# The fourth layer's expert network, computed densely or by tokens sorted into tiles of one expert

**Profiler page.** The page is one execution under the profiler, slowest core; times in us unless marked ns, Lnnn a source line. Parts: engine busy times, 40 slices in busy tenths (PEclk is TensorE's granted clock), DMA queues, the critical chain, the costliest instruction groups (busy, mean ns, idle before and its releaser), DMA issues. The chain is left out here.

```text
span 1284.9 us, 17012 instructions
## 1 busy us (share of the span) xinstructions
PE 1202.6 (94%) x5972; PEld 845.4 (66%) x5972; DVE 924.0 (72%) x1822; ACT 661.0 (51%) x1514; POOL 520.9 (41%) x423
## 2 busy tenths in 40 slices
PE   7989999999989999999899997999999988599998
PEld 2455656565557767433468884999999963268877
DVE  7967677676767997972543434899999999963355
ACT  3267777767655545544344434544444447352344
POOL 1068676666612321630064331555555530415520
PEclk9999999999999999999889999999999999899999
DMA  2132221221011101400444523011111000011112
GB/s 99 29 83 59 50 58 52 57 50 29 23 43 33 46 21 49 156 1 1 174 134 150 182 93 119 17 34 38 39 41 34 13 1 33 1 52 56 42 29 66
DMA packets 31939, 73.42 MB, mean 57 GB/s; under 512 B 5442, under 2 KB 15171, under 8 KB 29296
## 3 DMA queue, kind: packets, MB, share of 16 engines
q1 hardware_dynamic: 29280, 67.44, 17.1%
q0 software_dynamic: 1536, 3.86, 1.0%
q10 hardware_dynamic: 1040, 1.05, 0.2%
HBM read 55.89 MB, written 6.29 MB: 48 GB/s over the span
## 5 line engine op out<-in xcount | busy, mean ns | idle before, releaser
L186 POOL TENSOR_TENSOR sums<-scans 128x512 f32<-128x512 f32 x56 | 75.5, 1348 | 302.2 <-DVE scans L169 198.5
L593 POOL TENSOR_TENSOR probs<-probs,stats 128x512 f32<-128x512 f32 x64 | 83.9, 1310 | 103.7 <-DVE stats L765 103.7
L655 ACT ACTIVATE probs<-ps_s,stats 128x256 f32<-128x256 f32 (+1 forms) x256 | 104.3, 426 | 28.4 <-DVE stats L759 28.2
L203 DVE RECIPROCAL sums<-sums 128x256 f32<-128x256 f32 x56 | 97.4, 1740 | 21.5 <-POOL sums L191 21.5
L759 DVE CUSTOM_DVE_ANT_0 ps_s<-ps_s,mask 128x256 f32<-128x256 f32 (+1 forms) x256 | 83.2, 385 | 23.4 <-PE ps_s L891 23.1
L191 POOL TENSOR_TENSOR sums<-sums,terms 128x512 f32<-128x512 f32 x56 | 76.0, 1357 | 4.4
L2135 PE MATMUL K_ps_kvp<-K_wqkv_hi,K_xin_hi 128*128 128x256 f32 x256 | 74.8, 292 | 0.0
L1085 POOL TENSOR_TENSOR L3hid<-L3hid,L3sig 128x1024 f32<-128x1024 f32 x17 | 46.1, 2717 | 68.1 <-DVE L3hid L1193 37.8
L867 PE MATMUL ps_p<-xin,wkvq 128*128 128x512 f32 x144 | 70.1, 610 | 3.7 <-ACT qraw L644 1.8
L662 ACT ACTIVATE probT<-ps_t 128x768 f32<-128x768 f32 x64 | 52.2, 816 | 39.2 <-PE ps_t L902 39.2
L2135 PE MATMUL K_ps_kvp<-K_wqkv_lo,K_xin_hi 128*128 128x256 f32 x256 | 72.3, 283 | 0.0
(11 more groups left out here) (422 smaller groups left out, 3535.3 us busy)
## 6 DMA issues: line engine op xcount, KB each, us to landing
E_fc<-l_fc_dram SPq DMA_DIRECT2D x16, 1024.0 KB, 7.3
qswap<-qraw SPq DMA_DIRECT2D x60, 128.0 KB, 2.3
ahead<-l_wqkv_dram SPq DMA_DIRECT2D x16, 384.0 KB, 3.3
L3wgu<-L_w_dram SPq DMA_DIRECT2D x17, 256.0 KB, 2.6
L0wgu<-L_w_dram SPq DMA_DIRECT2D x14, 256.0 KB, 2.6
L3wdn<-L_w_dram SPq DMA_DIRECT2D x17, 128.0 KB, 2.0
wkvq<-w_l0a_dram SPq DMA_DIRECT2D x4, 512.0 KB, 4.2
wo<-w_l0a_dram SPq DMA_DIRECT2D x4, 512.0 KB, 3.7
```

What stands on the lines that cost most here:

```text
L186: pstep.mark(pool.tensor_tensor(sums[:, k, :, :], scans[:, k, :, 0, :], scans[:, k, :, 1, :], ALU.add))
L203: dstep.mark(dve.reciprocal(den, den))
L593: pool.tensor_tensor(p1, p1, rs[:, 0:2].unsqueeze(2).to_broadcast([P, 2, T]), ALU.mult)
L655: ins = act.activation(dst[:, i % 2, :], src[:, i % 2, :], ACT.Exp, bias=stats[:, g % 4, 4 + i:5 + i], scale=-1.0, accum_out=stats[:, g % ...
```

**Old kernel.**

- time, median of 3 runs: 1283.92 us (1282.8 to 1284.55)
- span of the profiled execution: 1284.9 us
- TensorE matmul busy: 1202.6 us (94%)
- TensorE weight load busy: 845.4 us (66%)
- VectorE busy: 924.0 us (72%)
- ScalarE busy: 661.0 us (51%)
- GpSimd busy: 520.9 us (41%)
- last stage, first instruction to the end of the span: 1129.2 to 1284.9 us

**Reference program.**

```python
def _L3_ffn_ref(hidden_states, gate_w, w_gate, w_up, w_down, sw_gate, sw_up, sw_down, shared_gate_w):
    x = hidden_states
    logits = jnp.einsum('bsh,eh->bse', x, gate_w)
    probs = jax.nn.softmax(logits, axis=-1)
    top_w, top_i = jax.lax.top_k(probs, K)                  # K = 2
    top_w = top_w / jnp.sum(top_w, axis=-1, keepdims=True)
    onehot = jax.nn.one_hot(top_i, E, dtype=x.dtype)        # E = 8
    combine = jnp.einsum('bsk,bske->bse', top_w, onehot)
    g = jnp.einsum('bsh,ehi->besi', x, w_gate)
    u = jnp.einsum('bsh,ehi->besi', x, w_up)
    h = jax.nn.silu(g) * u
    expert_out = jnp.einsum('besi,eih->besh', h, w_down)
    moe_out = jnp.einsum('besh,bse->bsh', expert_out, combine)
    sh = jax.nn.silu(x @ sw_gate) * (x @ sw_up)
    shared_out = sh @ sw_down
    shared_gate = jax.nn.sigmoid(x @ shared_gate_w)
    return moe_out + shared_out * shared_gate
```

**Change tried.** The last stage becomes `stage_routed`. The shared expert stays as it was, in 6 chunks. For the 8 experts, the 2,048 pairs of token and choice are sorted by expert on the chip into 23 tiles of 128 rows, each of one expert (an expert's last tile may be partly empty). For each tile GpSimd gathers 128 token rows by indirect DMA, TensorE turns them, multiplies them with the expert's gate and up weights (6 matmuls of 352 columns), turns the result and multiplies it with the down weights (6 matmuls of 256 columns), and GpSimd scatters the 128 rows to DRAM. Which expert's weights a tile uses is loaded into a register of TensorE. All 8 experts' weights are split into high and low parts in SBUF before the first tile. At the end the rows of both choices are read back, weighed, added, turned and added to the output. Four of the shared expert's twelve half chunks are put between tiles, its down products after the last tile. Semaphores of earlier stages are cleared and freed before three of the later stages, and three experts' weights are loaded in the stage before. The core of the diff:

```diff
+    def stage_routed(l, name):
...
+        ET, JW = 2 * NT // P + NE - 1, 24
+        GU, DN = CH * 2 * EH, 2 * C
+        PER = GU + DN
+        RING = 4
+        EARLY_CH = 4
+        EXTRA = {3: (4, 0), 8: (4, 1), 13: (5, 0), 18: (5, 1)}
...
+            xin_hi, xin_lo = sb("xin_hi", [P, CH, NT], F32R), sb("xin_lo", [P, CH, NT], F32R)
+            hid_hi, hid_lo = xin_hi, xin_lo
+            we_hi, we_lo = sb("we_hi", [P, NE * PER], F32R), sb("we_lo", [P, NE * PER], F32R)
...
+            ps_x, ps_e, ps_h, ps_o = ps_y[:, 0, 0, :], ps_y[:, 0, 1, :], ps_y[:, 1, 0, :], ps_y[:, 1, 1, :]
+            routed = ps_g, ps_u
...
+                def load_expert(e):
+                    sp.wait_ge(s["we_lo"], e - 2)
+                    sp.dma_start(wraw[e % 3], io[name + "_we"][e]).then_inc(ld_we[e % 3], 16)
...
+                for n in range(RING):
+                    sp.wait_ge(s[f"placed{n}"], 16 * len(range(n, ET, RING)))
+                for q in range(4):
+                    for k in range(2):
+                        first = k * NT + 2 * q * P
+                        sp.dma_start(rows[k][:, 2 * q:2 * q + 2, :],
+                                     chosen_dram[first:first + 2 * P, :].rearrange("(a p) d -> p a d", p=P)) \
+                            .then_inc(s[f"back{q}"], 16)
...
+                def expert_low(e):
+                    pool.wait_ge(s["we_hi"], e + 1)
+                    own = slice(e * PER, (e + 1) * PER)
+                    pool.tensor_tensor(we_lo[:, own], wraw[e % 3], we_hi[:, own], ALU.subtract).then_inc(s["we_lo"], 1)
+
+                def gather(j):
+                    need(pool, s["xt_done"], j - RING + 1)
+                    pool.indirect_dma_start(out=xrows[:, j % RING, :], out_offset=None, in_=tok_dram,
+                                            in_offset=bass.IndirectOffsetOnAxis(ap=tokeni[:, j:j + 1], axis=0),
+                                            bounds_check=NT - 1, oob_is_err=False).then_inc(s[f"gathered{j % RING}"], 16)
+
+                def place(j):
+                    pool.wait_ge(s["eo_ready"], j + 1)
+                    pool.indirect_dma_start(out=chosen_dram, out_offset=bass.IndirectOffsetOnAxis(ap=sloti[:, j:j + 1], axis=0),
+                                            in_=eo[:, j % RING, :], in_offset=None,
+                                            bounds_check=2 * NT - 1, oob_is_err=False).then_inc(s[f"placed{j % RING}"], 16)
+
+                pool.memset(h[:, :, EH:C], 0.0).then_inc(s["cleared"], 1)
+                for e in range(NE):
+                    expert_low(e)
+                pool.wait_ge(s["tok_stored"], 16)
+                pool.wait_ge(s["tokeni_ready"], 1)
+                for j in range(RING):
+                    gather(j)
+                pool.wait_ge(s["sloti_ready"], 1)
+                for n in range(ET):
+                    if n + RING < ET:
+                        gather(n + RING)
+                    if n >= 2:
+                        place(n - 2)
+                place(ET - 2)
+                place(ET - 1)
...
+                def expert_high(e):
+                    act.wait_ge(ld_we[e % 3], 16 * (e // 3) + 16)
+                    act.activation(we_hi[:, e * PER:(e + 1) * PER], wraw[e % 3], ACT.Identity).then_inc(s["we_hi"], 1)
...
+                def tile_high(j):
+                    act.wait_ge(s["xt_done"], j + 1)
+                    need(act, s["egu_done"], j - 1)
+                    act.activation(xt_hi[:, j % 2, :], ps_x[:, 0:C], ACT.Identity).then_inc(s["xt_hi"], 1)
+
+                def tile_silu(j):
+                    act.wait_ge(s["egu_done"], j + 1)
+                    need(act, s["ht_done"], j - 1)
+                    act.activation(h[:, j % 2, 0:EH], ps_e[:, 0:EH], ACT.Silu).then_inc(s["esilu_done"], 1)
+
+                def inner_high(j):
+                    act.wait_ge(s["ht_done"], j + 1)
+                    need(act, s["eo_done"], j - 1)
...
+                expert_high(1)
+                expert_high(2)
+                silu(0, 0)
+                expert_high(3)
+                silu(0, 1)
+                gu_split(2)
+                expert_high(4)
+                silu(1, 0)
+                act.wait_ge(s["wide_done"], 1)
+                act.activation(rowsb[:, :], ps_y[:, 0, :, :].rearrange("p a t -> p (a t)"), ACT.Identity) \
+                    .then_inc(s["rows_ready"], 1)
+                expert_high(5)
+                silu(1, 1)
+                gu_split(3)
+                silu(2, 0)
+                expert_high(6)
+                silu(2, 1)
+                gu_split(4)
+                silu(3, 0)
+                expert_high(7)
+                silu(3, 1)
+                gu_split(5)
+                tile_high(0)
+                tile_high(1)
+                act.wait_ge(s["cleared"], 1)
+                for n in range(ET + 1):
+                    if n < ET:
+                        tile_silu(n)
+                    if n + 2 < ET:
+                        tile_high(n + 2)
+                    if n >= 1:
+                        inner_high(n - 1)
+                    if n in EXTRA:
+                        silu(*EXTRA[n])
+                    if n == 20:
+                        dn_split(0)
+                    if n == 22:
+                        dn_split(1)
...
+                def tile_product(j):
+                    dve.wait_ge(s["esilu_done"], j + 1)
+                    x = h[:, j % 2, 0:EH]
+                    dve.tensor_tensor(x, x, ps_e[:, EH:2 * EH], ALU.mult).then_inc(s["eprod_ready"], 1)
+
+                def inner_low(j):
+                    k = j % 2
+                    dve.wait_ge(s["ht_hi"], j + 1)
+                    dve.tensor_tensor(ht_lo[:, k, :], ps_h[:, 0:C], ht_hi[:, k, :], ALU.subtract).then_inc(s["ht_lo"], 1)
...
+                def tile_out(j):
+                    dve.wait_ge(s["eo_done"], j + 1)
+                    need(dve, s[f"placed{j % RING}"], 16 * (j // RING))
+                    dve.tensor_copy(eo[:, j % RING, :], ps_o[:, 0:C]).then_inc(s["eo_ready"], 1)
...
+                for i in range(16):
+                    need(dve, s["table_done"], i - 7)
+                    dve.tensor_scalar(same[:, i % 8, :], offset, slot[:, 2, i:i + 1], None, ALU.is_equal).then_inc(s["same_ready"], 1)
+                    if i == 7:
+                        product(1, 0)
+                        gu_split(2)
+                        product(1, 1)
...
+                for n in range(ET + 2):
+                    if n < ET:
+                        tile_product(n)
+                    if n + 2 < ET:
+                        tile_low(n + 2)
+                    if n >= 2:
+                        tile_out(n - 2)
+                    if 1 <= n <= ET:
+                        inner_low(n - 1)
+                    if n in EXTRA:
+                        product(*EXTRA[n])
+                    if n in (1, 4, 6, 9, 11, 19):
+                        weigh((1, 4, 6, 9, 11, 19).index(n))
+                    if n == 21:
+                        dn_split(0)
+                    if n == 23:
...
+                def turn_rows(j):
+                    pe.wait_ge(s[f"gathered{j % RING}"], 16 * (j // RING) + 16)
+                    need(pe, s["xt_lo"], j)
+                    for k in range(CH):
+                        ins = pe.transpose(ps_x[:, k * P:(k + 1) * P], xrows[:, j % RING, k * P:(k + 1) * P], ident[:, :])
+                    ins.then_inc(s["xt_done"], 1)
+
+                def expert_gate_up(j):
+                    pe.wait_ge(s["xt_lo"], j + 1)
+                    need(pe, s["eprod_ready"], j)
+                    for k in range(CH):
+                        c = slice(k * P, (k + 1) * P)
+                        for m, (x, w) in enumerate(((xt_hi, we_hi), (xt_lo, we_hi), (xt_hi, we_lo))):
+                            ins = pe.matmul(ps_e[:, 0:2 * EH], x[:, j % 2, c], w[:, ds(of_tile[j] * PER + k * 2 * EH, 2 * EH)],
+                                            start=(k + m == 0), stop=(k == CH - 1 and m == 2))
+                    ins.then_inc(s["egu_done"], 1)
+
+                def turn_inner(j):
+                    pe.wait_ge(s["eprod_ready"], j + 1)
+                    need(pe, s["ht_lo"], j)
+                    for k in range(2):
+                        ins = pe.transpose(ps_h[:, k * P:(k + 1) * P], h[:, j % 2, k * P:(k + 1) * P], ident[:, :])
+                    ins.then_inc(s["ht_done"], 1)
+
+                def expert_down(j):
+                    pe.wait_ge(s["ht_lo"], j + 1)
+                    need(pe, s["eo_ready"], j)
+                    for k in range(2):
+                        c = slice(k * P, (k + 1) * P)
+                        for m, (x, w) in enumerate(((ht_hi, we_hi), (ht_lo, we_hi), (ht_hi, we_lo))):
+                            ins = pe.matmul(ps_o[:, 0:C], x[:, j % 2, c],
+                                            w[:, ds(of_tile[j] * PER + GU + k * C, C)],
```

(75 more changed lines are left out.)

316 lines of the change are left out of this document (added).

**After the run.** The edit cost 0.96% of the run time.

The changed kernel took 1297.98 us (median of 4 runs, 1295.27 to 1298.62) against 1284.24 us of the kernel before on the same chip. The ratio is 1.0096, 95% interval 1.008 to 1.0113: slower by about 12 us (0.0096 × 1284), and 1 us outside the range of the prediction.

A forecast was written before the change was run, and what follows sets the result against it. TensorE was taken to bound the last stage, with GpSimd close in the tiles. First tile at 1172, plus 78 us of tile loop and 24 us of tail, gave 1274 us, 11 us under before; range 1254 to 1297.

The forecast's parts named there:

- What goes away: Dense expert matmuls of the last stage: about 388 at 0.227 us, 88 us of TensorE work removed.
- The tile loop: Expert tiles: 23 at 2.9 us, 67 us, plus 11 us for shared half chunks between them, 78 us.
- feared register load: In each tile, the register load with twelve register-addressed matmuls, priced by no row, could stall TensorE: 3.9 us a tile.
- The start: Ahead of the tiles: sort and eight GpSimd splits at about 3.2 us; stage start at 1129, first tile at 1172.
- The tail: Behind the tiles: six down chunks take 16 us, but scatters, rows read back and last weights make it 24 us.
- Semaphores cleared in earlier stages: Clearing semaphores before three stages: 1 us in all.
- The strongest way to slower: In the tiles, register loads and address arithmetic stall TensorE, the clock falls: 3.9 us a tile, end at 1297; slower 0.27.

The follow-up runs named there:

- the five variants: Changed kernel with splits 6 and 7 earlier (1.0075), subtracts of 8 columns (0.9991), both (0.9964), one load moved (1.0054), or subtracts in four pieces (1.0094).

**Why the prediction was wrong.**

The prediction put the end at 1274 us, 11 us under the kernel before; the kernel took 1298 and was slower. The change slowed the kernel because the first expert tile starts too late. It removes about 90 us of dense matmuls, but the first tile's matmul came 61.5 us after the stage's first router matmul. The main cause is the subtracts on GpSimd that make the low parts of the experts' weights: with them cut to 8 columns and nothing else in the order changed, the kernel took 0.9991 of the time before (interval 0.9977 to 1.0005) where the change as made took 1.0096. With the ScalarE splits of the last two experts moved forward as well, it took 0.9964. Both kernels leave the low parts of the expert weights out of the result; no run here makes them at a lower cost.

**What goes away: right in kind, about 3 us low.** The prediction took 388 matmuls at 0.227 us off TensorE, 88 us. The traces count 600 high and low matmuls of 512 columns before and 216 after, 384 × 0.227 = 87 us. The first dense down chunk, which the prediction counted as four more, stands in the trace as 8 records 0.43 us apart, 3.4 us in place of 0.9. The shared chunks left run at the same pace at full clock.

**The tile loop: right in size, in part by luck.** It forecast 2.9 us a tile and 11 us for four shared half chunks, 78 us, GpSimd's gathers and scatters (2.6 us a tile) being close to the bound; measured 78.2. But the same loop took 73.8 to 78.8 us in the five variants, at a mean granted clock of 0.98 to 0.91. In the kernel after, its first 8 us ran at half clock behind the wait for the first gathered rows, and a wait of 2.4 us for a gather was followed by half clock again (0.50 from 1219.2 to 1221.2 us); the forecast had priced neither. Its feared register load took 0.3 us a tile and hardly shows in the chain of waits, and the register-addressed matmuls ran at the pace of their columns (six of 352 in 0.97 us, six of 256 in 0.71).

**The start: the step that failed.** The prediction said: "From the stage's start at 1129 I put the first tile at 1172". That is 40.6 us after the router's first matmul in the kernel before; measured were 61.5. The term was mis-sized by 20.9 us. It priced the eight subtracts (3.2 us each, 2.8 measured) and TensorE's work as durations of engines that do not touch each other, and gave no price to the sort's operations. With the subtracts cut and the two splits moved forward the first tile came after 44.8 us, so these two account for 16.7 of the 20.9 us.

- VectorE was held by GpSimd. Four steps of the sort that take 0.17 to 0.29 us when nothing is in the way took 2.3 to 2.7 us beside subtracts of 2.8 us. With the subtracts cut to 8 columns, the stretch from the counting of the tiles to the comparisons that build the sort's table fell from 11.6 to 4.4 us. The Trainium skill, "SBUF — State Buffer", "Who interferes with whom", says that "A DVE instruction with two SBUF inputs contends with a GpSimd instruction that reads SBUF"; "Summary: rules for kernel authors" on the same page of the Trainium skill adds that the second to issue fully blocks. The traces agree: a scan and a tensor_tensor with both inputs in SBUF waited, a reduce (0.22 us) and an operation with one input in PSUM (0.29 us) beside the same subtracts did not. "Who interferes with whom" in the Trainium skill also counts tensor_scalar in its two-port modes among those that contend; one with a single input of 24 columns took 2.3 us here beside a subtract, and 0.18 without, though no trace shows which mode it ran in.
- The wait was passed on. TensorE's third shared chunk waits for a VectorE split that stands behind the sort; it idled 10.4 us, and the chunk then began at half clock (matmuls 0.43 us apart, 0.23 at full). ScalarE's split of expert 6 stood behind that chunk's silu, expert 7's behind the next, and GpSimd's gathers behind both subtracts: 9.4 us between token numbers and first gather. The prediction saw the eight splits in GpSimd's list but not what each waits for in ScalarE's. Moving those two splits forward alone took 2.7 us off the kernel, which the intervals do not separate from nothing: their subtracts then held the sort, and the first tile came 2.4 us earlier.
- The stage began at half clock. The kernel before has two matmuls whose products nobody reads ahead of the router; the changed stage has none, TensorE was idle for 4.0 us there, the granted clock was 0.50 behind it against 1.00, and the router's matmuls took 7.0 us against 3.7. None of the runs put them back; by its size, 3.3 us, it is most of the 4.2 us between 44.8 and 40.6.

Cutting each subtract into four pieces changed nothing in the kernel's time (1.0094): short operations were held for 0.77 us and no longer 2.7, but more of them were.

**The tail: mis-sized by 4.9 us.** Forecast 24 us, measured 28.9. The down weights of the fifth shared chunk were asked for behind eight reads of rows and landed 5.7 us later; TensorE waited 4.6 us and did that chunk at half clock. With the weights asked for four reads earlier the tail took 27.0 us. The kernel took 5.4 us less (ratio 1.0054), but only 1.9 of them show in the tail. What the other 3 us of the tail are is open.

**Semaphores cleared in earlier stages: not visible.** The prediction put them at 1 us. The stage began 3.7 us earlier than before, but this varied by up to 4.3 us among kernels with the same earlier stages, so nothing is read from it.

The sum closes: 1274 + 20.9 + 0.2 + 4.9 − 3.7 = 1296.3 us, the span. The strongest way to slower that the prediction named, register loads and a 3.9 us tile, gave nearly the right time by the wrong mechanism, and that is luck. Its half-clock stretches did occur, but behind other waits: for the router, for VectorE and for gathered rows.

**What to carry to other kernels.**

Before work is put on GpSimd "beside" a chain of small VectorE operations, list which of these read two SBUF operands and charge each with the rest of the GpSimd instruction under way; here cutting that instruction up did not help and leaving most of its work out did; moving two of them forward alone gained little, as they then held other operations. Where a new stage begins with a serial preparation, follow each in-order list back by name until no wait is left: here four lists handed one stall around the circle. Where a stage is written anew, look for what the old one had only to keep TensorE busy: the two unread matmuls ahead of the router were lost here. And a large saving in matmuls is only worth what the path to the first of the new ones leaves of it.

**What the runs showed of the hardware.**

GpSimd's indirect DMAs are held too. In the kernel after, an ordinary gather or scatter takes 1.0 us; all five that started during a VectorE product of 128x1024 with both inputs in SBUF took 1.8 to 1.9. Two of them:

```profile
1206.68 1.22 DVE L1627 TENSOR_TENSOR mod<-mod,L3rowsb 128x1024 f32<-128x1024 f32 x1
...
1206.97 1.83 POOL L1478 DMA_INDIRECT chosen_out_scratch<-L3eo,L3sloti  x1 [2.04 <-DVE L3eo L1657]
...
1211.58 1.22 DVE L1627 TENSOR_TENSOR mod<-mod,L3rowsb 128x1024 f32<-128x1024 f32 x1
...
1211.75 1.94 POOL L1472 DMA_INDIRECT mod<-token_scratch,L3tokeni  x1 [0.30 <-issue]
```

The product kept its 1.22 us; the later one of the two waited. The second of these gathers is the one for whose rows TensorE then waited 2.4 us; how much of that wait is the hold, no run shows.

Weights addressed by a register cost TensorE nothing that the chain of waits of the kernel after shows once the loop is under way (start us, us, what; six matmuls of 352 columns, then six of 256, at full clock):

```profile
1203.77 0.97 PE L3ps_y L1825 x6
...
1204.96 0.71 PE L3ps_y L1842 x6
```

That is 0.16 and 0.12 us for one, the pace of their columns at 0.227 us for 512, and the register load took 0.3 us a tile.

TensorE's granted clock was 0.50, half of full speed, behind the 4.0 us in which it was idle ahead of the router, and the router's matmuls, the same 32 records, took 7.0 us there and 3.7 at 1.00. In the kernel before, 2.0 us of matmuls that nobody reads stood in those 4 us and it stayed at 1.00. A wait of 2.4 us in the loop was followed by half clock too, one of 2.8 us at 1174.9 us was not (matmuls 0.23 us apart behind it).
